# Moving the third part's subtract from GpSimd to VectorE, a later row send, and fewer filler matmuls

**Trace summary.** One profiled execution on the slowest core, in us unless ns is written; L12 is line 12 of the kernel. 1 busy time (PEld: TensorE's weight loads), 2 busy tenths in 40 slices (PEclk: granted clock), 3 DMA queues, 4 the chain that ended last, 5 costly groups with the idle time before them and its releaser, 6 DMA issues.

```text
span 928.8 us, 14103 instructions
## 1 busy us (share of the span) xinstructions
PE 835.9 (90%) x4796; PEld 537.5 (58%) x4796; DVE 496.4 (53%) x1897; ACT 433.3 (47%) x794; POOL 375.6 (40%) x549
## 2 busy tenths in 40 slices
PE   6999999899898899899999997699999999999920
PEld 2565546556565455456454454267787787787820
DVE  5675344778798798687867764241230220220245
ACT  1425335698797887787666564132202112112005
POOL 6236224656465463353573635621231221220433
PEclk9999999999999899999898998799999999999975
DMA  9662021212211220120333106320523514512342
GB/s 343 210 229 83 25 69 27 62 53 71 70 29 43 69 70 24 48 65 7 115 93 93 48 25 247 107 84 19 148 27 130 151 22 133 154 18 62 37 111 91
DMA packets 58662, 81.47 MB, mean 88 GB/s; under 512 B 8160, under 2 KB 52193, under 8 KB 56160
## 3 DMA queue, kind: packets, MB, share of 16 engines
q1 hardware_dynamic: 49520, 70.48, 23.5%
q0 software_dynamic: 7296, 9.47, 6.0%
q10 hardware_dynamic: 1776, 0.63, 0.3%
HBM read 35.37 MB, written 19.68 MB: 59 GB/s over the span
## 4 chain that ended last, share of the span: by engine, by line
PE 75%; DVE 11%; issue 5%; ACT 4%; POOL 4%; DMA 1%; POOLq 0%; SPq 0%; ACTq 0%; DVEq 0%
PE ps L1576 15%; PE ps L1562 15%; PE ps L960 6%; PE ps L909 5%; PE ps L1006 5%; PE ps L871 5%; PE ps L893 4%; PE ps L1032 3%; DVE junk L1160 3%; PE ps L977 3%; PE ps L1015 3%; PE ps L926 2%; PE ps L936 2%; ACT probs L684 1%; PE ps L1042 1%
## 5 line engine op out<-in xcount | busy, mean ns | idle before, releaser
L1160 DVE CUSTOM_DVE_ANT_0 junk<-ps,maskb 128x256 bf16<-128x256 f32 (+4 forms) x512 | 200.3, 435 | 83.1 <-PE ps L871 82.6
L684 ACT ACTIVATE probs<-ps 128x512 f32<-128x512 f32 (+1 forms) x304 | 156.7, 551 | 62.8 <-PE ps L893 60.6
L1600 ACT ACTIVATE hTe<-ps,qs 128x640 f32<-128x640 f32 x64 | 50.8, 794 | 218.2 <-PE ps L1562 218.2
L1517 POOL DMA_INDIRECT mixed_rows<-ysb,ids x40 | 62.1, 1552 | 220.8 <-DVE ysb L1675 217.9
L1576 PE MATMUL ps<-ks,hTe 128*128 128x256 f32 x640 | 143.3, 379 | 0.0
L1562 PE MATMUL ps<-dxT,qs 128*128 128x320 f32 x512 | 139.9, 433 | 0.5 <-DVE dxT L1653 0.5
L1576 PEld LDWEIGHTS ps<-ks,hTe 128*128 128x128 f32 x640 | 119.3, 190 | 15.1
L1562 PEld LDWEIGHTS ps<-dxT,qs 128*128 128x128 f32 x512 | 96.8, 190 | 39.7 <-DVE dxT L1653 0.8
L871 PE MATMUL ps<-ks,qs 96*128 96x256 bf16 (+4 forms) x512 | 106.6, 291 | 3.8 <-DVE nmax L1160 2.0
L893 PE MATMUL ps<-qs,ks 99*128 99x256 bf16 (+4 forms) x512 | 103.4, 288 | 6.5 <-DVE nmax L1160 3.5
L909 PE MATMUL ps<-probs,vaug 128*32 128x256 f32 (+4 forms) x1024 | 89.0, 421 | 9.0 <-ACT oT L693 3.3
(11 more groups left out here) (198 smaller groups left out, 1244.9 us busy)
## 6 DMA issues: line engine op xcount, KB each, us to landing
qs<-parts SPq DMA_DIRECT2D x96, 128.0 KB, 2.4
ks<-parts SPq DMA_DIRECT2D x96, 128.0 KB, 2.4
qs<-w SPq DMA_DIRECT2D x8, 1024.0 KB, 9.4
ks<-w SPq DMA_DIRECT2D x8, 1024.0 KB, 4.9
dispatched_rows<-att SPq DMA_DIRECT2D x8, 650.0 KB, 10.6
ks<-dispatched_rows SPq DMA_DIRECT2D x4, 650.0 KB, 7.3
x_sb<-xT SPq DMA_DIRECT2D x8, 256.0 KB, 3.8
mixed_rows<-h SPq DMA_DIRECT2D x4, 512.0 KB, 3.1
```

Source lines behind the costliest of these rows:

```text
L684: act.activation(probs_of(u)[:, heads[0]:heads[-1] + 1, :], turned_bank((u, half, i))[:, 0:len(heads) * w].rearrange("p (j n) -> p j n", n=w),
L1160: ins = dve.tensor_tensor_reduce(out=junk[:, b - (b > V_BANK), a * (hi - lo):(a + 1) * (hi - lo)], in0=score_bank((u, half, i))[:, a * (hi ...
L1517: pool.indirect_dma_start(out=acc, out_offset=bass.IndirectOffsetOnAxis(ap=ids[:, e, t:t + 1], axis=0), in_=ysb[:, e % 2, t, :], in_offset ...
L1600: act.activation(hTe[:, e % 2, m, :].rearrange("p (a n) -> p a n", a=2), ps[:, 2 * (n % 2):2 * (n % 2) + 2, 0:HC], ACT.Silu, bias=b1s[:, e ...
```

**Old kernel.**

- median of 3 runs: 931.26 us (930.58 to 933.36)
- profiled execution: 930.58 us, span 928.8 us, mean granted clock 0.952
- busy: TensorE 835.9 us (90%), VectorE 496.4, ScalarE 433.3, GpSimd 375.6
- chain that ended last: TensorE 75%, VectorE 11%, issue 5%, ScalarE 4%, GpSimd 4%
- GpSimd's part 2 (L600): 32 times, 1.157 us median, from 40.4 to 476.6 us
- ScalarE's `proj` copy (L769) waits for GpSimd: 7.1 us in 3 waits
- TensorE waits for GpSimd's selects (L565), 36 to 510 us: 3.0 us in 4 waits
- TensorE before its filler: busy 0.00 of 5 us from 585 us, granted clock 0.50
- granted clock during the filler: 0.50 to 596 us, 0.82 to 598, 1.00 after

**Computes.**

```python
h = tok(x[..., 0])                 # relu(h W0^T) * (h W1^T), 512 wide, then Wo^T
h = layernorm(h + attn0(h))        # 16 heads of 16, window |i - j| <= 64, softmax
h = layernorm(h + ffn0(h))         # activations to 8 bits, weights to -1/0/1, relu(g)^2 * u, 1024 wide
h = layernorm(h + attn1(h))        # 16 heads of 16, causal softmax
h = layernorm(h + moe(h))          # 8 experts, top 2, capacity 640 rows, silu, layernorm inside
```

**Modification.** GpSimd keeps the cast to part 1; the subtract that makes part 2 is now VectorE's, one step of `qkv` later than before, ahead of that step's own subtract. ScalarE sends the row maxima one half-step later, ahead of the exponentials instead of behind them. The filler has 26 matmuls for 38. VectorE no longer waits for its own mask copy.

```diff
-WARM_AT, WARM = 7, 38
+WARM_AT, WARM = 7, 26
...
                         pool.tensor_copy(parts[:, c - 2, 1, :], proj[:, c % 2, :]).then_inc(part1_done, 1)
-                        pool.wait_ge(part1_done, n + 1)
-                        pool.tensor_tensor(parts[:, c - 2, 2, :], proj[:, c % 2, :], parts[:, c - 2, 1, :],
-                                           ALU.subtract).then_inc(part2_done, 1)
...
+                    if e % 8 == 1 and 0 <= e < 2 * UNITS + 1:
+                        send_rows(e // 8)
                     for step in SCHED.get(eta, ()):
                         early(*step)
                     e = eta - TO_TURNED
                     if 0 <= e < 2 * UNITS:
                         exps(*divmod(e, 2))
-                    e = eta - TO_ROWS
-                    if e % 8 == 0 and 0 <= e < 2 * UNITS:
-                        send_rows(e // 8)
...
                     if phase == "qkv":
+                        j = c - 3
+                        if 0 <= j < 2 * NB:
+                            dve.wait_ge(part1_done, 2 * NB * i + j + 1)
+                            dve.tensor_tensor(parts[:, j, 2, :], proj[:, j % 2, :], parts[:, j, 1, :],
+                                              ALU.subtract).then_inc(part2_done, 1)
                         j = c - 2
...
                         dve.tensor_copy(maskb[:, :], mask_in).then_inc(mask_done, 1)
-                        dve.wait_ge(mask_done, 1)
```

**Outcome.** The kernel now needs 0.62% more time.

The kernel with the change takes 936.9 us (median of 10 runs, 934.48 to 941.21) against 932.07 us before (10 runs on the same chip). The ratio is 1.0062, 95% interval 1.0047 to 1.0078: slower by 5.8 us (0.0062 x 932.07). The profiled execution took 940.09 us, one of the longer ones, so its sizes are read with care and its places with confidence.

A forecast was written before the change was run, and what follows sets the result against it. It took TensorE as busy throughout where projections meet feed-forward, with little room on the other engines. Terms -3 (half likely), +4 (half hidden), +2 and -0.3 gave about +2 us: 933.2 us, range 927 to 940.

The forecast's parts named there:

- The wait for the mask copy: VectorE's wait for its own mask copy, dropped by the change: forecast to be worth nothing.
- VectorE's added busy time: Three stretches where projection meets feed-forward: 2.8 us of subtracts against 1.5 us left, about 1.3 us too much each, +4.
- by TensorE's own work: Half of the +4 us for VectorE's added work in the three stretches was forecast as hidden behind TensorE.
- The new order: ScalarE's projection copy waits for VectorE's subtract, about 1.5 us later, twice a batch; +2 us for what slack doesn't absorb.
- Relief on GpSimd: TensorE's 3.0 us of waits for GpSimd's selects, 36 to 510 us: at most about 3 us gained, half of it likely.
- The filler: Before the first expert rows: ending some 3 us sooner buys at most 0.3 us and risks a lower granted clock.
- The later send: ScalarE's later send of the row maxima: forecast to be worth nothing.

The follow-up runs named there:

- The other two pairs: Whole change with the send put back, against the kernel before: ratio 1.0082; kernel before with the shorter filler and later send: ratio 1.0005.

**Why the prediction was right on the direction and undersized its costs.**

**The whole.** Slower was forecast, 933.2 us with a range of 927 to 940; measured were 936.9 us, 5.8 us over the kernel before (ratio 1.0062, interval 1.0047 to 1.0078), where the sum had +2. (A difference in us is worked out here from the ratio, not from the two medians.) The main cause of the outcome is the subtract moved from GpSimd to VectorE: with it alone the kernel took 937.74 us against 932.95 (+5.3 us), and the kernel with the other two parts but without it took 932.16 against 932.39, no difference. The shorter filler adds 2.3 us alone (935.44 against 932.95), and the later send takes about 1.9 off (929.43 against 932.95, interval 0.9961 to 1.0000, so not clear of noise). The wait for the mask copy, forecast at nothing, was not taken alone; the three parts give 5.7 of the 5.8 us and leave nothing to see for it.

**VectorE's added busy time.** Forecast: about 1.3 us too much in each of three stretches where a projection meets a feed-forward, half of it hidden. The three stretches are the right ones, and 1.3 is close: with a third value buffer, so that ScalarE does not wait for the subtract there, each still lost 1.1 to 1.3 us between two turns of the row maxima. That is 3.5 us in all, where the sum had 2. What failed is the halving "by TensorE's own work": VectorE was busy for 9.79 of 10 us there, and between 206 and 223 us TensorE waited 0.9 us for VectorE's row maxima with three buffers, and not at all before. Part of the agreement on 1.3 is luck, as it took 0.69 us for each subtract; VectorE's next subtract, now beside a select of GpSimd, took 1.11 us for 0.78 before.

**The new order.** Forecast: ScalarE, which reuses one of two value buffers, waits until VectorE comes to the subtract; counted at 2 us. The trace of the kernel with the subtract alone shows it: ScalarE free at 204.84 us, the subtract done at 206.00, the copy at 206.08, and TensorE idle for 0.91 us behind it. A third buffer on that kernel brought it from 1.0057 to 1.0017 of before, 3.7 us. The mechanism was right, and so was its size at one place (1.5 us late forecast; the copy starts at 206.08 for 204.49 with three buffers). The term was too small by almost half: no slack absorbed it in the three stretches, where the third buffer gave back 1.49, 1.49 and 1.15 us. The Trainium skill, on the page "TensorE: Matmul & The Clock Gate", section "Architectural detail: the array is 16× 32×32, not 1× 128×128", says that ScalarE and VectorE work strictly first in, first out; the trace agrees: ScalarE stood idle for 1.24 us before the copy that couldn't start, and the exponentials behind it began at 207.40 us, for 205.79 with three buffers.

**Relief on GpSimd.** Forecast: at most 3 us, half of it likely, from TensorE's 3.0 us of waits for the selects. No run took this by itself, but the traces show part of it: from the turn of the row maxima at 73.78 us to that at 108.72 the kernel before takes 34.94 us, and all five kernels with the moved subtract about 33.88. That is 1.1 us of relief; the two waits that went are one of 0.4 us for a select and one of 0.5 us for GpSimd's parts of the row maxima, which the forecast did not count. With the subtract alone moved, the waits for the selects in question went only from 3.0 to 2.6 us. A kernel with GpSimd's subtract kept and 28 extra subtracts on VectorE was 8.5 us slower, against 1.6 with the moved subtract and three buffers, but the 6.9 us between are not GpSimd's alone: those extra subtracts also lengthened VectorE's others (29.4 us for 24.6), and 3 us of the distance arise from 495 to 530 us, where the granted clock fell to 0.69 and 0.62 in one trace and stayed at 1.00 in the other. The rest of the relief stays open.

**The filler.** Forecast: 12 fewer matmuls buy at most 0.3 us and risk the clock. The risk was named and not priced, and it came: with the filler alone shortened the kernel was 2.3 us slower, so the sign was missed. The request for the rows went out before or just after the filler's end, but they landed about 2 us later; TensorE idled 1.5 to 3.3 us, the granted clock went from 1.00 (2.4 GHz) to 0.50 (1.2 GHz), and in the kernel after the first 24 expert matmuls took 9.60 us for 6.73. From the request to the end, four traces with 26 filler matmuls take 332.3 to 332.9 us, and five of six with 38 take 329.3 to 329.8. The Trainium skill says on the same page, section "What's actually happening", that the slow clock is the default and activity releases it; the trace agrees, with 0.50 while TensorE had nothing to do before the filler, 1.00 by the filler's end, then 3.33 us of idle time, in which it fell (0.71 from 606 to 608 us), and 0.50 behind them.

**The later send.** Forecast: nothing. Measured: 1.9 us faster alone, at the edge of noise, and with the filler and the subtract in place 940.08 us without it for 936.9 with it, again about 1.9 us (1.0082 against 1.0062). TensorE's new waits for these rows (5.6 us in the kernel after, 5.2 with the send alone) cost nothing that shows, as they take the place of others: near 182 us it is 1.59 us for the rows, where the kernel before waited 0.84 us for ScalarE and 0.88 us for GpSimd. Why the send gains was not tried. In its one trace 1.3 us of the gain arises between 364 and 379 us, where the granted clock fell to 0.86 and 0.72 in the kernel before and stayed at 1.00 in this one.

**What does not add up.** Putting 38 filler matmuls back into the whole change left 1.1 us over before (interval 0.1 to 2.2), where single effects ask for 3.4. The other two pairs and the whole add up within 0.2 us, so this one stays open. The granted clock in the attention part is a candidate that no run tested. In the trace with 38 filler matmuls it stayed at 1.00 from 500 to 530 us, where the kernel before had 0.50 from 505 to 510 and 0.66 from 520 to 525, and the whole change 0.63 and 0.69 from 510 to 520; between the turns at 495.56 and 530.23 us that trace gained 3.3 us on before, and the whole change 0.7. Over 27 runs of the whole change the time goes with the mean granted clock: 934.5 to 935.3 us at 0.954, 938.9 to 940.1 at 0.947.

**What to carry to other kernels.**

Moving work to an engine that does it in 0.69 us for 1.16 can still lose: ask first where in the new engine's queue the result will appear, and who waits for it with how many buffers. When two busy engines walk the same schedule, a result that one needs in the same step in which the other makes it ties them together; one more buffer gave back 3.7 of 5.3 us here. A filler that holds the clock has to last until the data arrive, and its length in time depends on when the clock rises, so count it against the landing and not against the request. And before a step of 1 us between two traces is put down to the code, look at the granted clock in the same stretch, and for the same step in a run whose code is the same there.

**What the runs showed that was not expected.**

- Waits in the list for TensorE can be new, large and free: 5.2 us of them came with the later send, and the kernel was not slower.
- The filler of 38 matmuls lasted 11.21 us in the kernel before and 9.64 in the whole change with 38, because the clock rose sooner. There the filler ended 0.54 us before the rows, and the granted clock still fell for a moment:

```profile
592.15 9.64 PE L1582 MATMUL ps<-qgu,identb 128*128 128x512 bf16 x37 [6.06 <-POOLq L612]
...
602.33 0.91 PE L1547 MATMUL ps<-cst,qs 128*128 128x128 f32 x4 [0.54 <-DMA qs<-dispatched_rows]
```

  That trace takes 330.7 us from the request to the end (930.9 - 600.22), between the two groups.
- 28 subtracts with a median of 0.684 us, 22.3 us in all, on an engine that is 53% busy, made the kernel 8.5 us slower: the engine's average says little about what it can take in a stretch where it is 98% busy.
- The same instruction of VectorE took 0.69 us or up to 1.6 us: in the kernel before, all seven of the 32 subtracts of the first part that took over 0.85 us ran beside an instruction of GpSimd.
